# A third staging tile for the stored SSM product

### What does this kernel compute?

```python
xn = layernorm(x)                       # x: [8, 2048, 1024]; one batch row per core
ah = tanh(a)
y = scan(ah, b * xn)                    # y[t] = ah * y[t-1] + b * xn[t]
ssm = y @ w_out.T + b_out               # [2048, 1024] per core: "the SSM product"
for l in range(2):                      # two layers on the same xn
    h = h + local_attention(shift(h)) @ wo
    z = layernorm(shift(h)) @ w1        # [.., 2 * 2730]
    h = h + (z_a * gelu(z_g)) @ w2
out = x + ssm + h
```

### What was edited?

The product's staging tiles become three. Two stay where they were; the third is the tile `gel`, which has the same size (128 x 1024 bf16) and is otherwise written for the first time by the Gelu of the feed-forward's first unit. The waits that count stores are rewritten for three semaphores, and the first Gelu now waits for the stores of the third tile.

```diff
-        self.st_ssm = [sem(f'st_ssm{i}') for i in range(2)]
+        self.st_ssm = [sem(f'st_ssm{i}') for i in range(3)]
...
     def sso(self, tb):
-        o = 4096 + (tb % 2) * 512
+        if tb % 3 == 2:
+            return self.gel[:].rearrange('p a b -> p (a b)')
+        o = 4096 + (tb % 3) * 512
         return self.big[:, o:o + 512].bitcast(BF16)
...
 def sp_ssm_store(k, s, tb):
-    ... .then_inc(k.st_ssm[tb % 2], 16)
+    ... .then_inc(k.st_ssm[tb % 3], 16)
...
 def act_ys(k, a, n):
-    if hf == 0 and tb >= 2:
-        a.wait_ge(k.st_ssm[tb % 2], (tb // 2) * 16)
+    if hf == 0 and tb >= 3:
+        a.wait_ge(k.st_ssm[tb % 3], (tb // 3) * 16)
...
 def act_gelu(k, a, f, j):
+    if f * NJ + j == 0:
+        a.wait_ge(k.st_ssm[2], 5 * 16)
...
 def dve_gate(k, v, f, j):      # the same in pool_fin_load
     if n == 0:
-        v.wait_ge(k.st_ssm[0], 8 * 16)
-        v.wait_ge(k.st_ssm[1], 8 * 16)
+        v.wait_ge(k.st_ssm[0], 6 * 16)
+        v.wait_ge(k.st_ssm[1], 5 * 16)
+        v.wait_ge(k.st_ssm[2], 5 * 16)
```

More of the change, by code:

```diff
@@ L489, in sp_ssm_store @@
     s.wait_ge(k.a_ys, 2 * tb + 2)
-    s.dma_start(out=k.d_ssm[tb * 128:(tb + 1) * 128, :], in_=k.sso(tb)).then_inc(k.st_ssm[tb % 2], 16)
+    s.dma_start(out=k.d_ssm[tb * 128:(tb + 1) * 128, :], in_=k.sso(tb)).then_inc(k.st_ssm[tb % 3], 16)
 def sp_program(k, s):
@@ L1532, in pool_fin_load @@
         g.wait_ge(k.mm_o, 64)
-        g.wait_ge(k.st_ssm[0], 8 * 16)
-        g.wait_ge(k.st_ssm[1], 8 * 16)
+        g.wait_ge(k.st_ssm[0], 6 * 16)
+        g.wait_ge(k.st_ssm[1], 5 * 16)
+        g.wait_ge(k.st_ssm[2], 5 * 16)
     else:
```

### Where does the old version spend its time?

The page is one execution under the profiler, slowest core; times in us unless marked ns, Lnnn a source line. Parts: engine busy times, 40 slices in busy tenths (PEclk is TensorE's granted clock), DMA queues, the critical chain, the costliest instruction groups (busy, mean ns, idle before and its releaser), DMA issues.

```text
span 1519.9 us, 22055 instructions; the slowest of 8 cores (1504.4 to 1519.9 us)
## 1 busy us (share of the span) xinstructions
PE 1417.6 (93%) x6976; PEld 637.8 (42%) x6976; DVE 706.0 (46%) x1342; ACT 623.0 (41%) x878; POOL 279.9 (18%) x247
## 2 busy tenths in 40 slices
PE   4777877999999999999999999999999999998998
PEld 2433323444444444443444444444444344443443
DVE  3867644464345534463436434653456343522222
ACT  6765455525542453434342554245343534301110
POOL 3665440121003100211013100310021002120220
PEclk9989998999999999999999999999999999999999
DMA  9799997957944699549965798462444427777672
GB/s 208 192 150 165 128 130 143 205 178 173 179 139 126 189 169 180 148 122 211 175 164 153 182 168 176 126 201 91 114 137 121 129 75 208 216 230 212 182 236 106
DMA packets 78879, 248.30 MB, mean 163 GB/s; under 512 B 12592, under 2 KB 12976, under 8 KB 75184
## 3 DMA queue, kind: packets, MB, share of 16 engines
q1 hardware_dynamic: 50896, 181.16, 41.6%
q0 software_dynamic: 27152, 65.28, 29.4%
q10 hardware_dynamic: 720, 0.46, 0.1%
HBM read 275.43 MB, written 54.79 MB: 217 GB/s over the span
## 4 chain that ended last, share of the span: by engine, by line
PE 80%; DMA 8%; DVE 3%; issue 3%; ACT 3%; POOL 1%; ACTq 0%; SPq 0%; DVEq 0%; POOLq 0%
PE psF L709 21%; PE psF L692 18%; PE psF L689 18%; PE psX L582 8%; DMA ssm<-big 4%; PE psX L645 3%; DMA big<-w_b 3%; PE psX L614 2%; PE psX L633 2%; PE psF L633 2%; DMA big<-x 1%; PE psF L559 1%; PE psX L722 1%; PE psF L683 1%; ACT tmp L931 1%
## 5 line engine op out<-in xcount | busy, mean ns | idle before, releaser
L709 PE MATMUL psF<-big 128*128 128x512 bf16 (+1 forms) x1408 | 340.6, 382 | 2.0 <-DMA big<-w_b 2.0
L689 PE MATMUL psF<-stgF,big 128*128 128x512 bf16 x1344 | 318.6, 380 | 11.3 <-DMA big<-w_b 7.3
L692 PE MATMUL psF<-stgF,big 128*128 128x512 bf16 x1344 | 319.8, 381 | 0.0
L1275 DVE SCALAR_TENSOR_TENSOR big<-psF,cols,gel 128x512 bf16<-128x512 f32 (+1 forms) x176 | 132.0, 750 | 360.9 <-PE psF L692 255.4
L931 ACT ACTIVATE tmp<-psX,ebias 128x1024 bf16<-128x1024 f32 (+3 forms) x152 | 159.0, 1046 | 153.6 <-PE psX L614 152.8
L961 ACT ACTIVATE gel<-psF,cols 128x512 bf16<-128x512 f32 x168 | 114.5, 682 | 242.5 <-PE psF L689 241.8
L709 PEld LDWEIGHTS psF<-big 128*128 128x128 bf16 (+1 forms) x1408 | 125.9, 98 | 179.6 <-issue 60.2
L692 PEld LDWEIGHTS psF<-stgF,big 128*128 128x128 bf16 x1344 | 132.3, 98 | 160.9 <-issue 4.2
L689 PEld LDWEIGHTS psF<-stgF,big 128*128 128x128 bf16 x1344 | 128.9, 98 | 157.3 <-issue 16.6
L1244 DVE TENSOR_TENSOR tmp<-tmp,mask 128x256 bf16<-128x256 bf16 (+1 forms) x152 | 54.3, 358 | 211.3 <-ACT tmp L931 210.9
L1476 POOL TENSOR_SCALAR ri<-ss 128x8 f32<-128x8 f32 x64 | 16.4, 256 | 657.9 <-DVE ss L1201 657.9
(11 more groups left out here) (131 smaller groups left out, 1334.9 us busy)
## 6 DMA issues: line engine op xcount, KB each, us to landing
big<-w_b SPq DMA_DIRECT2D x336, 256.0 KB
big<-w_b SPq DMA_DIRECT2D x64, 672.0 KB
wq<-wqo_b SPq DMA_DIRECT2D x25, 1024.0 KB, 6.4
w_b<-w1p POOLq DMA_DIRECT2D x8, 2752.0 KB, 77.0
w_b<-w2p POOLq DMA_DIRECT2D x4, 2752.0 KB, 43.3
big<-x SPq DMA_DIRECT2D x16, 512.0 KB, 7.2
wq<-x POOLq DMA_DIRECT2D x4, 2048.0 KB, 18.4
out<-wq POOLq DMA_DIRECT2D x16, 512.0 KB, 3.9
```

The lines of the kernel that those rows point to most:

```text
L689: ins = t.matmul(k.psF[0:ln, b + 1, :], w[:, (8 + kt) * ln:(9 + kt) * ln], k.stgF[:, f % 2, kt, :], start=kt == 0, stop=kt == 7)
L692: ins = t.matmul(k.psF[0:ln, b, :], w[:, kt * ln:(kt + 1) * ln], k.stgF[:, f % 2, kt, :], start=kt == 0, stop=kt == 7)
L709: ins = t.matmul(k.psF[:, m % 2, :], k.wring(n)[0:ln, j * 128:(j + 1) * 128], k.hid(j)[0:ln, :], start=j == 0, stop=j == NJ - 1)
L1275: v.scalar_tensor_tensor(k.hid(j)[0:ln, :], k.psF[0:ln, 2 * (j % 2), :], k.cols[0:ln, col:col + 1], k.gel[0:ln, j % 2, :], ALU.add, ALU.mu ...
```

### How long did it take before?

| | |
|---|---|
| Time, median of 3 runs | 1529.13 us (1525.59 to 1664.22) |
| Profiled execution, its own time | 1521.46 us |
| Its span (slowest core, core 7) | 1519.9 us |
| Busy: PE / DVE / ACT / POOL | 93% / 46% / 41% / 18% |
| First and last copy of the SSM product | start at 134.8 and 255.3 us |
| First weight load of the feed-forward | issued at about 257.1 us, 5.09 us in the chain of waits |
| First TensorE products of the feed-forward | 262.65 us |
| Conversion of the first half of w2 | issued at 208.5 us |

### Did it help?

Run time stayed within half a per cent, down by 0.39%.

The kernel with three staging tiles takes 1521.06 us (median) against 1527.36 us before: a ratio of 0.9961, 95% interval 0.9945 to 0.9978, some 6 us. The prediction was 1511 us (1501 to 1522): the time lies just inside its slow end, but the interval of the ratio is a gain of 3 to 8 us, where 16 were forecast.

What follows compares the result with a forecast made beforehand. The prediction took a staging tile's round trip to bound the kernel from 131 to 257 us. Waits 19 us plus clock 3 minus collision 6 gave 16 us, from about 1527 to 1511 us, 8 times in 10 between 1501 and 1522.

Steps and rivals of the forecast that it cites:

- the round trip of a staging tile: From 131 to 257 us, ScalarE's copy waited 18.1 us for stores and TensorE 19.2 us for that copy.
- a store is a latency and not a rate: SSM product's stores: two issued 5.6 us apart each took 11.9 us, so three in flight should not make each much longer.
- way to the other side: Opening stage: full DMA engines make a third store lengthen all; first loads come 6 us late, 1533 us; no chance given.
- nearly all of the 19.2 us goes: SSM product: three tiles spread the round trip over three row blocks, removing TensorE's waits for copies, put at 19 us.
- the clock: TensorE from 169 to 257 us, at 0.90: fewer pauses return about half of 6.8 us lost, 3 us.
- the price of the collision: First weight load after the stage meets the conversion and may take 11.9 us, not 5.09: about 6 us lost.
- The rival that the stores on the queue hold the load up: First weight load waits behind SSM stores on SyncE's queue; moving the last three gives about 1512 us; no chance given.

### Why was the prediction wrong in size, though right in mechanism?

**The main cause: the gain of the shorter stage ran into a weight conversion.** The third tile took 15.5 us off the opening stage (last copy of the product at 252.3 us before, 236.8 us after, means of the cores). But the first weight load of the feed-forward then started while the DRAM-to-DRAM conversion of w2's first half was still under way, and the gap from the last copy to the first feed-forward product grew from 7.2 to 17.1 us: 9.9 of the 15.5 us went there. With that conversion put behind the first product the gap was 7.2 us again and the kernel took 1513.46 us in place of 1521.06. With the same conversion moved onto the first load in the kernel with two tiles, the gap grew to 13.6 us without any third tile.

**Right: the round trip of a staging tile bound the stage.** The prediction held that ScalarE's copies waited for stores and TensorE for the copies. TensorE's wait for these copies fell from 19.9 to 7.3 us (mean of the cores).

**Right: a store is a latency and not a rate.** The prediction read this from two stores 5.6 us apart that each took 11.9 us. With up to three in flight the median store took 12.5 us on the slowest core, before 12.0 us. Its way to the other side, in which three stores only lengthen one another, did not happen. What makes the 12 us is the conversion beside the store: over all cores of these kernels, a store with no conversion in flight landed after 2.0 to 3.1 us.

**The term furthest off: "nearly all of the 19.2 us goes", put at 19 us.** On the core it was read from (7), the wait for copies fell by 11.7 us, and TensorE's idle time in the stretch by only 9.3 us, since other waits grew. One that grew is the wait for the attention masks (L635 for L1248, before L633 for L1244), from 2.6 to 5.2 us on that core, first before, then after:

```profile
PE psX L633 <- DVE tmp L1244: 2.6, 3, 1.0
```

```profile
PE psF L561 <- ACT big L847: 6.5, 4, 1.7
PE psX L635 <- DVE tmp L1248: 5.2, 4, 1.9
PE psX L635 <- DVE tmp L1257: 2.0, 2, 1.7
```

And single stores still took up to 15.0 us, which three tiles do not hide everywhere. The chain of waits of core 1 after, around 175 us, shows one more thing that paces the stage; how much of the rest it accounts for is not measured:

```profile
174.23 1.20 DVE big L1133
175.59 2.68 POOL big L1522
178.48 1.44 issue
180.27 1.66 DVE big L1133
182.09 1.14 POOL big L1522
```

Here the scan on VectorE (L1133) and its scaling on GpSimd (L1522) follow one another in turn.

**Mis-sized the other way: the clock, put at 3 us.** On core 7 the same 436 recorded matmuls were busy 94.01 us of 121 us before and 86.33 us of 104 us after:

```profile
135.00:256.00 121.00, 94.01 (x436) 37.51 (x435) 67.97 (x106) 60.15 (x88) 42.86 (x24) 0.90 0.97 131
```

```profile
136.00:240.00 104.00, 86.33 (x436) 35.39 (x435) 70.07 (x107) 60.05 (x89) 42.85 (x24) 0.98 1.02 139
```

That is 7.7 us less work time at a granted clock of 0.98 in place of 0.90, and 9.3 us less idle time. Together the two terms gave 17.0 us on that core, where 22 were forecast. That their sum is no further off is in part luck: one term came out at half its size, the other at more than double.

**Mis-sized: the price of the collision, put at 6 us.** It was foreseen, and priced by a single store, 11.9 us less 5.09 (which is 6.8, so already near 7). The first load took 14.53 us on the slowest core, 9.4 us more than before; the gap grew by 9.9 us in the mean. A store is not the like of this load: the first product waits for two transfers of 256 KB, a store is one, and with the engines nearly free the load took 5.09 us and a store 2.0 us. The next loads of the ring follow the first at once, but they do so in the kernel before as well; what part of the price is theirs is not shown. In the chain of core 7 the load took 11.84 us, as priced, but it came behind 2.33 us in which SyncE issued the first of the two transfers, about 0.5 us before.

**Left out of the sum: the clock behind the collision.** TensorE, busy for only 6.2 of the 16 us from 239 to 255 us on core 1, came back at the lower clock, and the first eight products took 3.57 us, before 1.89. So the first Gelu of the feed-forward gained only 3.9 us (258.8 against 262.8 us, means of the cores), where the first product had gained 5.6.

**The sum.** It was not 19 + 3 - 6 = 16 us, but 15.5 - 9.9 = 5.6 us at the first product: the stage was shortened by 6.5 us less than the 22 forecast, and the collision took 3.9 us more. The medians differ by 6.3 us, but the way from the first product to the end can't be followed in these two profiled executions: the spans of their cores have the means 1512.9 us before and 1513.6 us after. The profiled execution of the kernel before was quicker, by that mean, than each of the 19 others of its kernel of which every core's time is on record (1513.7 us and more). So the nearness of 5.6 and 6.3 proves nothing.

**The rival that the stores on the queue hold the load up** fell: with the last three stores issued by ScalarE on its own queue the kernel took 1522.27 us, and the first product started at 253.5 us, as without it (253.9). The gap was 2.9 us shorter, but the stage ended 2.5 us later. This agrees with what the Trainium skill states in "DMA: Bandwidth & Descriptors", section "Rules for kernel authors", that spreading DMAs over issuing engines does not bring bandwidth, since they run on the same 16 DMA engines.

### What carries over to other kernels?

A stage that ends earlier meets traffic that used to be over: before pricing a shorter stage, list every transfer in flight at its old end, when it lands, and what the next stage loads first. Transfers that nothing needs yet are best issued behind the first load of the next stage; here that doubled the gain, from a ratio of 0.9961 to 0.9914, though some 3 us of it came due again within the next unit. Price a collision by all that the next stage waits for, not by one smaller transfer, and add the clock that a pause costs.

### What did the runs show of the hardware that was not expected?

- A DMA share of 1.0 does not tell the rate. In one and the same trace it stood beside quite different rates: first with stores and conversions, then with weight loads and the conversion of w2, at 132 and at 222 GB/s (windows of core 7 after):

```profile
230.00:245.00 15.00, 12.29 (x51) 5.31 (x52) 9.02 (x15) 7.97 (x12) 0.00 (x0) 0.89 1.03 132
245.00:260.00 15.00, 5.89 (x23) 2.29 (x21) 1.78 (x3) 1.24 (x1) 0.00 (x0) 0.77 1.00 222
```

- A store of 256 KB took 2.0 us with the engines free (the last one before) and mostly 10 to 16 us beside the conversions, nearly the same with two tiles (median 12.0 us, core 7) or three (12.5 us, core 1).
- Within the stage the granted clock rose from 0.90 to 0.98 when TensorE's waits for copies fell (19.2 to 7.5 us on core 7), which was worth almost as much (7.7 us) as the idle time saved (9.3 us). From 239 to 255 us on core 1, the wait for the first load, it was 0.82, a mean over the two levels of 1.2 and 2.4 GHz, and TensorE was busy 6.19 of 16 us; the eight products behind it took 3.57 us, and the eight after the next took 1.73 us.
